# A four-layer graph network: rows taken by stripes of every 97th node group, with three rearranged layers

**Profile.** How to read it: one execution, slowest core, us unless ns; L and a number is a source line. 1 busy time by engine, 2 the same in 40 slices (tenths; PEclk the granted TensorE clock), 3 DMA queues, 4 the chain that set the end, 5 groups by cost and what they waited for, 6 DMA issues and landing times. The chain is left out here.

```text
span 5292.5 us, 129823 instructions
## 1 busy us (share of the span) xinstructions
PE 4126.0 (78%) x23476; PEld 3100.1 (59%) x23477; DVE 3384.3 (64%) x12175; ACT 2880.2 (54%) x6080; POOL 3081.5 (58%) x3244
## 2 busy tenths in 40 slices
PE   6977776776688886776499999988887267777777
PEld 2334444776577765665477777767776145555555
DVE  7988894664377775786333333328886257777777
ACT  6835552775366664775333333327775245655565
POOL 0057773777655675767643345536567577777771
PEclk9989997998799998787699999999998679999999
DMA  0023332776455554887444444438887356666664
GB/s 22 0 63 105 101 105 77 217 218 192 121 174 165 176 181 148 267 267 236 141 138 132 135 138 146 151 119 271 279 283 255 122 160 201 203 196 202 198 199 145
DMA packets 584982, 879.45 MB, mean 166 GB/s; under 512 B 96714, under 2 KB 252114, under 8 KB 584890
## 3 DMA queue, kind: packets, MB, share of 16 engines
q1 hardware_dynamic: 456314, 646.24, 36.8%
q0 software_dynamic: 100352, 180.83, 14.2%
q10 hardware_dynamic: 28224, 51.39, 2.6%
HBM read 465.62 MB, written 412.49 MB: 166 GB/s over the span
## 5 line engine op out<-in xcount | busy, mean ns | idle before, releaser
L985 PE MATMUL banks<-M,OH 128*128 x9408 | 1427.7, 309 | 418.1 <-POOLq L603 212.8
L985 PEld LDWEIGHTS banks<-M,OH 128*128 128x128 f32 x9408 | 1291.4, 211 | 478.0 <-issue 452.8
L574 POOL DMA_INDIRECT M<-table_a,six x1176 | 1123.0, 955 | 470.7 <-issue 327.1
L574 POOL DMA_INDIRECT M<-table_b,six x784 | 776.3, 990 | 680.9 <-PE banks L985 449.1
L663 ACT ACTIVATE AG<-banks x1176 | 634.4, 590 | 764.4 <-PE banks L985 732.5
L681 ACT ACTIVATE HO<-H,BI,SC 128x128 f32 (+1 forms) x1176 | 484.2, 482 | 283.6 <-DVE BI L1399 259.1
L569 POOL DMA_INDIRECT edges_by_block<-pack,pos_i x392 | 377.8, 964 | 420.3 <-DVE pos_i L1238 308.3
L1352 DVE TENSOR_TENSOR OH<-banks,dstrel 128x1024 f32<-128x1024 f32 x392 | 478.7, 1222 | 125.4 <-PE banks L985 113.2
L574 POOL DMA_INDIRECT M<-table_pairs,dix x392 | 403.1, 1028 | 119.5 <-issue 100.6
L663 ACT ACTIVATE HT<-banks 128x512 f32<-128x512 f32 x686 | 406.9, 593 | 93.5 <-PE banks L901 86.9
L574 POOL DMA_INDIRECT M<-table_pairs,six x392 | 377.5, 963 | 128.2 <-issue 111.0
(11 more groups left out here) (293 smaller groups left out, 7838.5 us busy)
## 6 DMA issues: line engine op xcount, KB each, us to landing
XZ<-state SPq DMA_DIRECT2D x490, 256.0 KB
table_a<-T SPq DMA_DIRECT2D x294, 256.0 KB
state<-T SPq DMA_DIRECT2D x294, 256.0 KB
state<-H SPq DMA_DIRECT2D x196, 256.0 KB
h_turned<-HT ACTq DMA_DIRECT2D x196, 256.0 KB
table_pairs<-T SPq DMA_DIRECT2D x98, 512.0 KB
M<-messages SPq DMA_DIRECT2D x98, 512.0 KB
XZ<-in_x SPq DMA_DIRECT2D x194, 256.0 KB
```

The lines of the kernel that those rows point to most:

```text
L574: nc.gpsimd.indirect_dma_start(out=M[:, slot, :], out_offset=None, in_=table, in_offset=bass.IndirectOffsetOnAxis(ap=idx, axis=0)).then_in ...
L985: last = mm(banks[:, ds(sums_at[k], P)], OH[:, b * US + k, :], source[:, ds(rows_at[k], P)], start=False, stop=False, skip_group_check=True)
```

**Timings so far.**

| what | value |
|---|---|
| median of 3 runs | 5299.61 us (5296.61 to 5311.13) |
| the profiled execution | 5294.31 us, span 5292.5 us |
| PE busy | 4126.0 us (78%) |
| VectorE busy | 3384.3 us (64%) |
| GpSimd busy | 3081.5 us (58%) |
| ScalarE busy | 2880.2 us (54%) |
| mean granted TensorE clock | 0.91 of full speed |
| the six walks, read off the step matmuls of each 100 us | about 885-1412, 1425-2020, 2055-2590, 2590-3500, 3545-4108, 4200 to the end |
| 1600-1700 us: PE, DVE busy | 86.94, 75.12 us of 100 |
| 3700-3800 us: PE, DVE busy | 84.64, 80.92 us of 100 |
| 2900-3000 us: PE, ACT busy | 100.00, 37.23 us of 100 |

**Computes.**

```python
src = randint(50000); dst = sort((50000 * uniform(50000) ** 2).astype(int32))
h = relu(layernorm(x)); x += L0(h)   # two convs: segment_sum((h * ns @ W)[src], dst) * nd + b
h = relu(layernorm(x)); x += L1(h)   # concat[h, mean of h[src] over dst] @ W.T + b
h = relu(layernorm(x)); x += L2(h)   # twice: h @ Ws + (mean of h[src]) @ Wn + b, relu between
h = relu(layernorm(x)); x += L3(h)   # segment_sum(gelu([h[src], h[dst], ew] @ We1 + be1) @ We2 + be2, dst), MLP, layernorm
```

**Modification.** It renumbers nodes: superblock g now holds the four-node groups p * 97 + g for p from 0 to 127, every 97th one; nodes from 49664 up stay where they are. The setup works the new number out for `src` and `dst` with vector operations in f32, and `x` and the output are read and written in pieces of 2 KB at a stride of 97 of them. In the phases with d = 2 and d = 5 the order of parts in the slots of VectorE and ScalarE is another. In the phase with d = 4 the walk swaps its operands, so that sums come out with features on partitions: ScalarE copies the eight tiles of a window into one buffer (`MS`), the transposes and the copy after them go, and VectorE scales the sums by a row of inverse degrees, loaded with a broadcast DMA. Edges are loaded 390 to a partition with the last 80 as pairs. The loads of weights are issued by ScalarE's queue.

```diff
+STRIPES = GROUPS - 1
+        def striped(t, r):
+            return t[0:STRIPES * W4, :].rearrange("(p s j) d -> p (s j d)", s=STRIPES, j=Q4)[:, ds(r, W4)]
+        MS = HO[:, :, :].rearrange("p b (j d) -> p (b j) d", j=Q4)
...
-                sp.dma_start(rows_of(i, b), rows(a["x"], g)).then_inc(in_[b], 16)
+                sp.dma_start(rows_of(i, b), striped(a["x"], g * W4)).then_inc(in_[b], 16)
...
-                sp.dma_start(XB[:, b, :], node_rows(a["x"], spot(g, FULL - 1))).then_inc(in_[b], 16)
+                sp.dma_start(XB[:, b, :], striped(a["x"], spot(g, FULL - 1))).then_inc(in_[b], 16)
...
-                sp.dma_start(node_rows(out, spot(g, FULL - 1)), T2[:, b, :]).then_inc(st[b], 16)
+                sp.dma_start(striped(out, spot(g, FULL - 1)), T2[:, b, :]).then_inc(st[b], 16)
...
-                sp.dma_start(t[0:whole, :], a[name][0:whole * full].rearrange("(p c) -> p c", c=full)).then_inc(s_load, 16)
-                sp.dma_start(t[whole:whole + 1, 0:EDGES - whole * full],
-                             a[name][whole * full:EDGES].rearrange("(p c) -> p c", p=1)).then_inc(s_load, 16)
+                sp.dma_start(t[:, 0:even], a[name][0:even * P].rearrange("(p c) -> p c", c=even)).then_inc(s_load, 16)
+                sp.dma_start(t[0:left // 2, even:even + 2], a[name][even * P:EDGES].rearrange("(p c) -> p c", c=2)).then_inc(s_load, 16)
...
+            def scales4(i, b):
+                g = 2 * i + b
+                need(sp, s_ht, g + (at(4, "ht") - 1))
+                stand(sp)
+                sp.dma_start(ES[:, b, :], rdr_row.rearrange("(g j) p -> g (j p)", j=Q4)[ds(g, 1), :].broadcast_to([P, W4])).then_inc(rl[b], 16)
-            staggered(sp, [(0, loaded(4, h3_d, Z, (s_mma, "mma"), in_)), (0, loaded(4, states[3], XB, (s_t2, "t2"), late)),
-                           (2, whole_rows(4, states[4], T2, (s_t2, "t2"), sv)), (2, placed(4, tabs[0], T1, (s_t1, "t1"), st))])
+            staggered(sp, [(0, scales4), (0, loaded(4, h3_d, Z, (s_mma, "mma"), in_)), (3, loaded(4, states[3], XB, (s_t2, "t2"), late)),
+                           (5, placed(4, tabs[0], T1, (s_t1, "t1"), st)), (5, whole_rows(4, states[4], T2, (s_t2, "t2"), sv))])
...
-            staggered(act, [(4, normed(2, None)), (1, sums(1)), (4, turned(2)), (5, product(2)), (3, deviations(2, (s_pre, at(2, "pre"))))])
+            staggered(act, [(4, normed(2, None)), (1, sums(1)), (3, deviations(2, (s_pre, at(2, "pre")))), (4, turned(2)), (5, product(2))])
...
+            def step_tiles(i, b):
+                w = 2 * i + b
...
+                act.wait_ge(tiles_ready, ((v[15] >> 16) & 511) + (TILES * 3 + 1))
+                stand(act)
+                act.wait_ge(win_done, w + WINS * 3)
+                stand(act)
+                for k in range(US):
+                    last = copy(MS[:, k, :], M[:, :, :].rearrange("p t d -> p (t d)")[:, ds(rows_at[k], P)])
+                last.then_inc(s_ms, 1)
-            staggered(act, [(5, product(4)), (0, sums(3)), (2, turned(4)), (3, hidden4)])
+            staggered(act, [(6, product(4)), (0, step_tiles), (1, sums(3)), (4, hidden4)])
-            staggered(act, [(4, normed(5, None)), (1, sums(4)), (5, product(5)), (4, turned(5)), (3, deviations(5, (s_pre, at(5, "pre")))), (4, turned_stored(5, h5_d))])
+            staggered(act, [(4, normed(5, None)), (1, sums(4)), (3, deviations(5, (s_pre, at(5, "pre")))), (4, turned(5)), (5, product(5)), (4, turned_stored(5, h5_d))])
...
+                    if ph == 3:
+                        pe.wait_ge(s_ms, w + 1)
...
+                        if ph == 3:
+                            last = mm(banks[:, ds(sums_at[k], P)], MS[:, k, :], OH[:, b * US + k, :],
+                                      start=False, stop=False, skip_group_check=True)
+                            continue
                         last = mm(banks[:, ds(sums_at[k], P)], OH[:, b * US + k, :], source[:, ds(rows_at[k], P)],
                                   start=False, stop=False, skip_group_check=True)
-            staggered(pe, [(0, walk(3)), (2, turn_rows(4, HO)), (3, hidden4), (4, out4)])
+            staggered(pe, [(0, walk(3)), (3, hidden4), (4, out4)])
...
             for t, lo, hi in ((src_o, slo, shi), (dst_o, dlo, dhi)):
                 v.tensor_scalar(cut_j[:], t[:], Q4 - 1, None, ALU.bitwise_and)
-                link(v.tensor_scalar(cut_i[:], t[:], 9, 2, ALU.logical_shift_right, ALU.logical_shift_left))
+                link(v.tensor_scalar(cut_i[:], t[:], 2, None, ALU.logical_shift_right))
+                link(v.tensor_copy(row_f[:], cut_i[:]))
+                link(v.tensor_scalar(cut_i[:], row_f[:], 0.5, 1.0 / STRIPES, ALU.add, ALU.mult))
+                link(v.tensor_copy(turn_f[:], cut_i[:]))
+                link(v.scalar_tensor_tensor(rest_f[:], turn_f[:], float(-STRIPES), row_f[:], ALU.mult, ALU.add))
...
-            staggered(dve, [(5, roots), (5, offsets), (4, summed_rows), (4, stats), (4, variances), (0, onehots(1)),
+            staggered(dve, [(4, summed_rows), (4, stats), (4, variances), (0, onehots(1)), (4, roots), (4, offsets),
                             (6, added(2, lambda i, b: [q(Z4(i, b))], sv, "sv"))], chain, 2)
...
-                need(dve, s_tr, g + (at(4, "tr") - 1))
-                by_row = rdr[:, ds(g * Q4, Q4)].rearrange("p (j o) -> p j o", o=1).broadcast_to([P, Q4, P])
-                v.tensor_tensor(q(HO[:, b, :]), q(held(i, b)), by_row, ALU.mult).then_inc(s_pre, 1)
+                dve.wait_ge(rl[b], i * 16 + 16)
+                stand(dve)
+                need(dve, s_mma, g + (at(4, "mma") - 1))
+                stand(dve)
+                v.tensor_tensor(HT[:, b, :], held(i, b), ES[:, b, :], ALU.mult).then_inc(s_ht, 1)
...
-            staggered(dve, [(0, onehots(3)), (5, added(4, lambda i, b: [q(XB[:, b, :])[:, 2 * h:2 * h + 2, :] for h in range(2)], sv, "sv")), (1, pre4), (3, based4)], chain, 1)
+            staggered(dve, [(0, onehots(3)), (6, added(4, lambda i, b: [q(XB[:, b, :])[:, 2 * h:2 * h + 2, :] for h in range(2)], sv, "sv")), (2, pre4), (5, based4)], chain, 1)
-            staggered(dve, [(5, roots), (5, offsets), (4, summed_rows), (4, stats), (4, variances), (0, onehots(4)),
+            staggered(dve, [(4, summed_rows), (4, stats), (4, variances), (0, onehots(4)), (4, roots), (4, offsets),
                             (6, added(5, lambda i, b: [four(be1bc)], st, "st"))], chain, 2)
```

More of the change, by code:

```diff
@@ L147, in program @@
         deg_row = dram("deg_row", [BLOCKS, P])
+        rdr_row = dram("inverse_degree_row", [BLOCKS, P])
         steps_d = dram("message_steps", [1, WINS, STEPW], I32)
@@ L211, in program @@
         dT = tmp("dT", [BC, 2, W4]); blkrep = tmp("blkrep", [BC, Q4, P]); nblk = tmp("nblk", [BC, Q4, P])
-        dgT = tmp("dgT", [BC, W4])
+        dgT = tmp("dgT", [BC, W4]); rgT = tmp("rgT", [BC, W4])
         ge = tmp("ge", [BC, 512])
@@ L265, in program @@
         link_v = sem("vector_link")
-        s_x1 = sem("x_biased")
+        s_x1 = sem("x_biased"); s_rgc = sem("inverse_rows_read"); s_rst = sem("inverse_rows_stored"); s_ms = sem("tiles_in_steps")
+        rl = pair("inverse_rows_loaded")
         s_var = sem("variances_made"); s_sd = sem("deviations_made"); s_pre = sem("rows_prepared"); s_ho = sem("rows_normed"); s_tr = sem("rows_turned"); s_ht = sem("turned_copied")
@@ L274, in program @@
         est = pair("messages_stored"); etl = pair("messages_loaded")
-        ONE = {"pre": [1] * 7, "var": [1, 0, 1, 1, 0, 1, 1], "sd": [1, 0, 1, 1, 0, 1, 1], "ho": [1, 1, 1, 1, 0, 1, 0], "tr": [1] * 7, "ht": [1] * 7,
+        ONE = {"pre": [1, 1, 1, 1, 0, 1, 1], "var": [1, 0, 1, 1, 0, 1, 1], "sd": [1, 0, 1, 1, 0, 1, 1], "ho": [1, 1, 1, 1, 0, 1, 0], "tr": [1, 1, 1, 1, 0, 1, 1], "ht": [1] * 7,
                "mm": [1, 1, 1, 0, 1, 1, 1], "t1": [1, 1, 1, 0, 1, 1, 0], "t2": [0, 0, 1, 0, 1, 1, 0],
@@ L350, in _ @@
         def _(sp):
-            full = NP // P
-            whole = EDGES // full
+            even = EDGES // P
+            left = EDGES - even * P
             sp.wait_ge(s_pad, 3)
             for t, name in ((src_o, "src"), (dst_o, "dst"), (ew_o, "edge_weight")):
-                sp.dma_start(t[0:whole, :], a[name][0:whole * full].rearrange("(p c) -> p c", c=full)).then_inc(s_load, 16)
-                sp.dma_start(t[whole:whole + 1, 0:EDGES - whole * full],
-                             a[name][whole * full:EDGES].rearrange("(p c) -> p c", p=1)).then_inc(s_load, 16)
@@ L359, in _ @@
[L359 to L377, removed]
@@ L378, in _ @@
-            assert len(loads) == NLOADS - 1
-            for dst_, src_ in loads:
-                sp.dma_start(dst_, src_, allow_slow_non_contiguous=True).then_inc(s_w, 16)
+                sp.dma_start(t[:, 0:even], a[name][0:even * P].rearrange("(p c) -> p c", c=even)).then_inc(s_load, 16)
+            for t, name in ((src_o, "src"), (dst_o, "dst"), (ew_o, "edge_weight")):
```

(85 more changed lines are left out.)

**Effect.** The kernel now needs 2.7% less time.

The kernel after took 5158.31 us (median of 4 runs, 5154.39 to 5161.02), the kernel before 5299.0 us; the ratio is 0.9729, 95% interval 0.9713 to 0.9746. The profiled execution's span went from 5292.5 to 5159.0 us, 133.5 us less.

What follows compares the result with a forecast made beforehand. The prediction took GpSimd's gather issue and the slot (one window plus one superblock's dense work) as bounds; leveling 65, slots 40 and phase 4 50, less setup 12, took 143 us off 5300: about 5155 us, range 5070 to 5230.

Steps and rivals of the forecast that it cites:

- Each walk is bound by the larger of two paces: Walks over edges: no shorter than about 503 us of gathers, nor than the slot's pace, 576 us in walk 2.
- Leveling, 65 us: Walks 1, 2, 3 and 5: about equal superblocks remove what uneven stretches lose beyond the larger bound, 65 us in all.
- four differences: Walks 2, 5, 1 and 3: from about 595, 563, 527 and 535 us to 576, 543, 503 and 503.
- The reordered slots, 40 us: Phases 2 and 5: a shorter chain from variance to normed rows, with PE at 87 and 85%, saves 40 us.
- Phase 4, 50 us: Fourth walk, PE full: dropping transposes that keep PE busy 60 us, some of it overlapped, saves 50 us.
- The way to slower: Phase 4: single buffer puts ScalarE's eight copies, some 3 us, in series 98 times, costing 300 us; slower given 0.05.
- The setup, 12 us lost: Setup: some twenty-odd added vector operations in series, each below 693 ns, cost 12 us.

**Why the total was right, and two of its terms were not.**

The kernel went from 5299.0 to 5158.31 us; 5155 us had been forecast. The main cause is that the second walk over the edges reached the pace of the gathers, 632 to 554 us, through its reordered slots and the even numbering together; next comes the fourth walk, from which PE's transposes were taken, 950 to 902 us.

**Each walk is bound by the larger of two paces, the gathers' and the slot's: right.** From the first gather to the last, walks 1, 2 and 3 of the new kernel take 511, 504 and 507 us, against the bound of 503 us worked out from 78 gathers in 100 us. Walk 2 is there only with both parts: from start to start it took 632 us at first, 616 with the even numbering alone, 588 with the new order alone and 554 with both. The slot's pace is borne out too: with the even numbering alone the step matmuls of walks 2 and 5 took 578 and 543 us from first to last, where 576 and 543 had been worked out.

**Leveling, 65 us: near, from figures that do not give it.** The forecast's four differences (595 to 576, 563 to 543, 527 and 535 to 503) add up to 95 us, not 65, and it gave no reason for counting less. The even numbering alone shortened walks 1 to 5 by 54 us, and taking it out of the new kernel lengthened them by 72. What the 95 had too large are walks 1 and 3: from the first step matmul to the last they fell from 523 and 525 only to 516 and 510 us. In walk 1 the numbering was worth 6 us, in walk 2 16 us with the old order and 34 with the new. From start to start, walks 1 and 3 still stand 37 and 31 us above the bound, 29 and 26 of it with no gather at all between one walk's last and the next one's first, which no numbering touches. In walk 2 that part is 50 us, in walk 5 65.

**The reordered slots, 40 us: too high, and for phase 5 wrong in sign.** The forecast reasoned that a shorter chain from variance to normed rows helps where PE is not full, and gave both phases a gain. In phase 2 the new order brought 62 us (616 to 554), or 44 without the even numbering. In phase 5 it cost 38 us (570 to 608): with both engines' old order put back there the kernel took 5115.58 us, ratio 0.9687. Both signs sum to 24 us, near enough to 40 that the total hid it. The step that failed is the transfer from phase 2 to phase 5 by nothing but the busy shares of PE (87 and 85%). The two old orders were not the same: phase 2's had ScalarE's copy of the products behind the turned rows, phase 5's ahead of them. That difference alone isn't the cause, for with the copy moved ahead walk 5 took 618 us. Nor is it one engine: with ScalarE's old order alone put back the walk took 600 us, with VectorE's alone 614. In both phases the new order traded ScalarE's wait for offsets (79.4 us in 400 in phase 2, 67.0 in phase 5) for one for variances (63.3, and 48.1 with 12.2). Yet VectorE's wait for copies of products fell in phase 2 (51.6 to 24.2) and rose in phase 5 (10.1 to 21.9), where 21.3 us of waiting for normed rows came on top, and PE's wait before the first matmul of a window fell in phase 2 from 36 to 6 us in 400 and rose in phase 5 from 38.5 to 51.5. Why it rose isn't settled. It is hardly the traffic: with the DMA share brought from 0.81 to 0.64, walk 5 still took 598 us.

**Phase 4, 50 us: right, with its reason.** PE was at 100% and its transposes took 60 us busy. With phase 4 put back as it was the walk is 950 us, with the new one 902. The way to slower, copies in series with the walk at 300 us, didn't come: the eight copies take 1.7 us, not 3, and four more of them a window lengthened the walk by 4 us at most.

**The setup, 12 us lost: the cost was right and the gain was missed.** Renumbering costs 8 to 12 us. But the edge loads had run on 127 partitions at 25 GB/s and now run on 128. With the old loads put back in the new kernel the first gather came some 20 us later; without the renumbering it came at 866 us against the old kernel's 882, 16 us sooner. Both together moved it from 882 to 878. This part of the diff was given no term.

Term by term: 65 forecast and 54 measured, 40 and 24 (62 less 38), 50 and 48, -12 and +4. The measured ones make 130 us, and the profiled executions differ by 133.5; the medians, on which the forecast was made, differ by 140.7. The forecast of 143 was near partly by luck: the slots' term was 16 us too high and the setup's 16 too low, and the 65 had not come out of its own figures.

**What to carry to other kernels.**

When a loop has a producer with a fixed pace beside slots with their own, even out the producer's work and shorten the slot together: here the two brought 16 and 44 us alone and 78 together. An order of parts that helps in one phase is to be timed apart in each phase that gets it: here the same new order won 62 us in one and lost 38 in the other, and leaving it out of one phase turned 0.9729 into 0.9687. A forecast whose total is right can have terms of the wrong sign, which only runs of single parts show.

**What the runs showed of the hardware that had not been expected.**

- GpSimd's gathers of 128 rows have a floor that nothing here moved: 0.95 to 0.98 us busy each in walks 1, 2, 3 and 5, and never more than 79 in 100 us, one every 1.27 us, in any run. The edge walk of 784 gathers takes 1138 to 1145 us to the end of the kernel in every run.
- Loads on 127 partitions moved 25 GB/s at a DMA share of 0.07; with 128 partitions they and the weights' loads beside them moved 272 together. Putting the old loads of the three arrays of 195 KB back, with their tails and the weights behind them, cost 20 us.
- A 128x128 copy on ScalarE between two buffers in SBUF takes 0.214 us in a row of eight, though each is 296 ns long from start to end, so it is cheap enough to hide beneath a full PE.
